# A new order for TensorE between the last mix of attention and the selection of tokens

### What is the reference?

```python
# layer 0: conv, conv, gate -> c3; q, k, v from c3; strictly causal softmax over 4096 tokens
c3 = c3 + (tile(atten, 8) @ W3 + b3)          # "mix"
x = x + c3                                    # T: the tokens, 4096 x 128
# layer 1
z = ln(t, eps=1e-5)
t = t + einsum('bts,bsd->btd', einsum('btd,bsd->bts', z, z), z)     # = z @ (z^T z), the Gram matrix G
z2 = ln(t, eps=1e-5)
logits = z2 @ gate_w.T + gate_b               # 64 experts
probs = softmax(logits, axis=tokens)
vals, idx = top_k(probs over tokens, 8)       # 8 tokens for each expert
pooled = sum_k z2[idx] * vals
h = gelu([pooled, 1] @ weight1); out = [h, 1] @ weight2
t = t + scatter_add(out * vals at idx)
```

### Which lines change?

The order of TensorE's queue from the last scores to the selection is new, and the other engines' queues follow it. Group 6's normalisation on ScalarE (`z`, `z_more`) moves behind the last exponentials, its Gram product behind the last values, and its transposes (`zt`) behind the last mix. `turn_raw(4)` moves from before the Gram product of group 7 to behind it. `lin(4)` moves ahead of `first_logits(3)`, and `lin(6)` and `lin(7)` ahead of `spread(1)`, `second_logits(2)` and `second_logits(3)`. A spread alternates between its two column halves, the last one is cut into halves, and the steps of `turn_out`, with waits of their own, lie between. The warm-up ahead of the selected probabilities has 12 products in place of 7. ScalarE copies the logits in another order, and GpSimd negates the mean behind the power instead of ahead of it.

```diff
@@ -50,7 +50,7 @@
 E, HID = 64, 512
 EQ = 4
 RING_BANKS = (2, 3, 4, 6, 7)
-LAST_BANKS = {("mh0", 7): 2, ("mh1", 7): 3, ("gram", 7): 6, ("zt", 7): 7}
+LAST_BANKS = {("gram", 6): 7, ("zt", 6): 6, ("mh0", 7): 2, ("mh1", 7): 3, ("gram", 7): 6, ("zt", 7): 7}
 ESL = 8
 BATCH = 4
 QUAD = 32
@@ -64,7 +64,7 @@
 VROW = 3 * 32
 
 
-WARM_START, WARM, WARM_OUT = 4, 7, 5
+WARM_START, WARM, WARM_OUT = 4, 12, 5
 HT = TOK // 2
 PAIRS = GROUPS // 2
 LOGIT_BANKS = (0, 1, 4, 5)
@@ -166,9 +166,11 @@
             beside[g][COPY_AT + MIX_LATER].append(("mix", g - 1))
         later = {"qkv": g + 2, "stack": g + 2, "v": g + 2, "ct": g}
         for name, part in PLACES.items():
+            if g == GROUPS - 1 and name in ("z", "gram"):
+                continue
             if name != "qkv" and 0 <= later.get(name, g - 1) < GROUPS:
                 place(g, part, (name, later.get(name, g - 1)))
-        if g:
+        if 0 < g < GROUPS - 1:
             place(g, Z_MORE, ("z_more", g - 1))
         if g + 2 < GROUPS:
             at = QKV_UNIT[g]
@@ -194,7 +196,7 @@
             if g and u == COPY_AT:
                 out += [("copy", g - 1)]
     g = GROUPS - 1
-    out += [("copy", g)]
+    out += [("z", g - 1), ("z_more", g - 1), ("copy", g), ("gram", g - 1)]
     out += [("mix", g), ("stats", g), ("z", g), ("gram", g)]
     return out
 
@@ -308,7 +310,9 @@
     uses = {"qkv": ("qk",), "v": ("v",), "fold": ("fold",), "mix": ("mh0", "mh1"), "ct": ("ct",),
             "gram": ("gram", "zt"), "gw": ("gw",)}
     for st in PLAN:
-        misc_order += [(k, st[1]) for k in uses.get(st[0], ())]
+        misc_order += [(k, st[1]) for k in uses.get(st[0], ()) if (k, st[1]) != ("zt", GROUPS - 2)]
+        if st == ("mix", GROUPS - 1):
+            misc_order.append(("zt", GROUPS - 2))
         if st[0] in ("max", "exp"):
             score_order.append(st)
         if st[0] in ("c1", "c2a", "c2b") and st[2] % HALF == HALF - 1:
@@ -585,7 +589,7 @@
         ORDER = [PAIRS * h + m for m in range(PAIRS) for h in range(2)]
         lin_ps, st2, mv2, ve2, pw2, rs2 = (signal(n) for n in (
             "lin_products", "ln2_stats", "ln2_mean_var", "ln2_var_eps", "ln2_rstd", "ln2_shift"))
-        z2_act, t1_out = signal("z2_of_scalar"), signal("t1_out")
+        z2_act, t1_out, neg2 = signal("z2_of_scalar"), signal("t1_out"), signal("ln2_mean_negated")
         raw_ps, raw_out, raw_used = (signal(n) for n in ("tokens_turned", "tokens_copied", "tokens_in_logits"))
         logit_ps, logit_copied, spread_ps, logit_out, top_out = (signal(n) for n in (
             "logit_products", "logits_copied", "rstd_spread", "logits_out", "pair_top8"))
@@ -952,10 +956,10 @@
                     mm.then_inc(mmm.sem, 1)
 
                 if g == GROUPS - 1:
+                    turn(("zt", g - 1), zr[:, :, :].rearrange("p t c -> p (t c)"))
                     for i in range(4):
                         turn_raw(i)
                     first_logits(0)
-                    turn_raw(4)
                     first_logits(1)
 
             def centre(g):
@@ -1019,7 +1023,8 @@
                         pe.wait_ge(z_out.sem, z_out.at(g))
                     mm = pe.matmul(bank[:, 0:C], zr[:, r, :], zr[:, r, :], start=(r == 0), stop=(r == NT - 1))
                 mm.then_inc(mmm.sem, 1)
-                turn(("zt", g), zr[:, :, :].rearrange("p t c -> p (t c)"))
+                if g != GROUPS - 2:
+                    turn(("zt", g), zr[:, :, :].rearrange("p t c -> p (t c)"))
 
             stages = {"ready": ready, "c1": c1, "c2b": lambda g, n: c2("c2b", g, n, 1),
                       "c2a": lambda g, n: c2("c2a", g, n, 0), "qkv": qkv, "max": max_scores, "fold": fold,
@@ -1076,29 +1081,31 @@
                                    skip_group_check=True)
                 mm.then_inc(logit_ps.sem, 1)
 
-            def spread(m):
-
-
+            def spread(m, halves=(0, 1)):
+
+
+                for h in halves:
+                    pe.wait_ge(pw2.sem, pw2.at(2 * m + h))
                 if m == 0:
                     pe.wait_ge(gg_out, 1)
                 elif m == 2:
                     pe.wait_ge(logit_out.sem, logit_out.at(0))
                 else:
                     pe.wait_ge(t1_out.sem, t1_out.at(5 + m // 2))
-                for h in range(2):
-                    pe.wait_ge(pw2.sem, pw2.at(2 * m + h))
-                    for r in range(NT):
+                for r in range(NT):
+                    for h in halves:
                         mm = pe.matmul(spread_bank(m)[E * h:E * h + E, 128 * r:128 * r + 128],
                                        rs[:, 2 * m + h, 1, r:r + 1].broadcast_to([128, E]), ident, start=(r == 0), stop=True,
                                        skip_group_check=True)
-                mm.then_inc(spread_ps.sem, 1)
+                if 1 in halves:
+                    mm.then_inc(spread_ps.sem, 1)
 
             def turn_out(n):
 
 
-                pe.wait_ge(t1_out.sem, t1_out.at(GROUPS - 1))
-                if n == 0:
-                    pe.wait_ge(logit_copied.sem, logit_copied.at(PAIRS - 1))
+                pe.wait_ge(t1_out.sem, t1_out.at(2 * n + 1))
+                if n < 2:
+                    pe.wait_ge(logit_copied.sem, logit_copied.at(n))
                 if n >= 2:
                     pe.wait_ge(logit_out.sem, logit_out.at((1, 3)[n - 2]))
                 for t in range(4 * n, 4 * n + 4):
@@ -1109,6 +1116,7 @@
                                        start=(t % 4 == 0), stop=False, skip_group_check=True)
                 mm.then_inc(t1_ps, 1)
 
+            turn_raw(4)
             turn_raw(5)
             lin(0)
             gate_gram()
@@ -1118,25 +1126,29 @@
             lin(2)
             first_logits(2)
             lin(3)
+            lin(4)
             first_logits(3)
             second_logits(0)
-            lin(4)
-            second_logits(1)
             spread(0)
             lin(5)
+            second_logits(1)
+            lin(6)
+            lin(7)
+            spread(1)
             second_logits(2)
-            lin(6)
-            spread(1)
             second_logits(3)
-            lin(7)
             spread(2)
-            spread(3)
-            for n in range(4):
-                turn_out(n)
+            turn_out(0)
+            spread(3, (0,))
+            turn_out(1)
+            spread(3, (1,))
+            turn_out(2)
+            turn_out(3)
 
 
             pe.wait_ge(s_fb, 64)
             pe.wait_ge(t1_out.sem, t1_out.at(GROUPS - 1))
+            pe.wait_ge(logit_copied.sem, logit_copied.at(PAIRS - 1))
             pe.matmul(ps[:, 7, :], xc[0:E, X_SEL:X_SEL + 128], fb1[:, :], start=True, stop=False, skip_group_check=True)
 
             stay_warm(WARM)
@@ -1392,10 +1404,16 @@
             def mix(g):
 
                 if g == GROUPS - 1:
-                    for i in range(5):
+                    copy_zt(g - 1)
+                    for i in range(4):
                         copy_raw(i)
 
             def turned(g):
+
+                if g != GROUPS - 2:
+                    copy_zt(g)
+
+            def copy_zt(g):
 
                 act.wait_ge(s_w3, 1)
                 act.wait_ge(mmm.sem, mmm.at(midx[("zt", g)]))
@@ -1425,6 +1443,7 @@
                 act.wait_ge(logit_ps.sem, logit_ps.at(m))
                 act.activation(p[:, GT * m:GT * m + GT], logit_bank(m), ACT.Copy).then_inc(logit_copied.sem, 1)
 
+            copy_raw(4)
             copy_raw(5)
             act.wait_ge(gg_ps, 1)
             act.activation(foldr[:, :], ps[:, 6, 0:E], ACT.Copy).then_inc(gg_out, 1)
@@ -1437,8 +1456,11 @@
                            scale=0.0).then_inc(pd_zero, 1)
             for n in range(GROUPS):
                 normalise(n)
-                if n in (1, 3, 4, 5):
-                    copy_logits(n - 2 if n > 2 else 0)
+                if n in (1, 3):
+                    copy_logits(n // 2)
+                if n == 5:
+                    copy_logits(2)
+                    copy_logits(3)
 
 
             act.wait_ge(s_most, 2)
@@ -1977,11 +1999,12 @@
                 mean, var = (mv[:, n, :, k:k + 1].rearrange("p t a -> p (t a)") for k in range(2))
                 pool_e.wait_ge(mv2.sem, mv2.at(n))
                 pool_e.sem_inc(s_held, 1)
-                pool_e.tensor_scalar(moved, mean, -1.0, None, ALU.mult)
                 pool_e.tensor_scalar(var_eps, var, EPS, None, ALU.add).then_inc(ve2.sem, 1)
                 pool_e.wait_ge(ve2.sem, ve2.at(n))
                 pool_e.tensor_tensor(power, var_eps, con[:, K_POW:K_POW + NT], ALU.pow).then_inc(pw2.sem, 1)
+                pool_e.tensor_scalar(moved, mean, -1.0, None, ALU.mult).then_inc(neg2.sem, 1)
                 pool_e.wait_ge(pw2.sem, pw2.at(n))
+                pool_e.wait_ge(neg2.sem, neg2.at(n))
                 pool_e.tensor_tensor(moved, moved, power, ALU.mult).then_inc(rs2.sem, 1)
```

### What did one profiled run look like?

The page is one execution under the profiler, slowest core; times in us unless marked ns, Lnnn a source line. Parts: engine busy times, 40 slices in busy tenths (PEclk is TensorE's granted clock), DMA queues, the critical chain, the costliest instruction groups (busy, mean ns, idle before and its releaser), DMA issues.

```text
span 359.9 us, 6422 instructions; the slowest of 8 cores (355.7 to 359.9 us)
## 1 busy us (share of the span) xinstructions
PE 333.6 (93%) x2388; PEld 242.5 (67%) x2388; DVE 250.0 (69%) x578; ACT 187.9 (52%) x335; POOL 100.7 (28%) x133
## 2 busy tenths in 40 slices
PE   0898999999999999999999998999999899798994
PEld 0487989899978988877856754655545576674222
DVE  2989978978797778588688789889321477691033
ACT  2478645526245445454545665666799477531001
POOL 6000054759593452322401211102010146300000
PEclk9999999999999999999999999999999999899999
DMA  7710110200001001001010029529500199459903
GB/s 134 248 65 3 36 39 7 86 2 0 3 0 32 0 2 29 2 1 32 0 31 0 2 97 283 235 84 288 242 2 1 43 309 353 153 188 304 328 3 117
DMA packets 8030, 34.02 MB, mean 95 GB/s; under 512 B 1344, under 2 KB 1984, under 8 KB 4800
## 3 DMA queue, kind: packets, MB, share of 16 engines
q1 hardware_dynamic: 8000, 33.62, 28.7%
HBM read 32.57 MB, written 1.05 MB: 93 GB/s over the span
## 4 chain that ended last, share of the span: by engine, by line
PE 66%; DVE 11%; issue 2%; ACT 1%; POOL 1%; DVEq 0%; POOLq 0%; ACTq 0%
PE ps L801 17%; PE ps L933 9%; PE ps L903 7%; PE ps L881 7%; PE ps L1182 4%; DVE mpart L1637 4%; PE ps L1007 3%; PE ps L1060 2%; PE ps L950 2%; PE ps L1020 2%; PE ps L1201 2%; PE ps L863 1%; PE ps L1091 1%; PE ps L1162 1%; PE ps L999 1%
## 5 line engine op out<-in xcount | busy, mean ns | idle before, releaser
L1352 ACT ACTIVATE ex<-ps 128x512 f32<-128x512 f32 (+1 forms) x136 | 74.2, 586 | 53.4 <-PE ps L903 42.7
L1637 DVE TENSOR_REDUCE mpart<-ps 128x1 f32<-128x512 f32 (+2 forms) x144 | 87.0, 639 | 21.0 <-PE ps L881 18.8
L801 PE MATMUL ps<-cp,w2s 128*128 128x256 f32 (+1 forms) x576 | 89.5, 291 | 0.8 <-DVE cp L1605 0.6
L801 PEld LDWEIGHTS ps<-cp,w2s 128*128 128x128 f32 x576 | 78.7, 189 | 12.3 <-issue 7.8
L881 PE MATMUL ps<-kst,qst 128*128 128x512 f32 (+2 forms) x144 | 55.4, 404 | 0.4 <-DVE qm L1660 0.2
L903 PE MATMUL ps<-qm,kst 128*128 128x512 f32 (+2 forms) x144 | 52.0, 394 | 0.8 <-DVE qm L1660 0.3
L933 PE MATMUL ps<-ex,vs 128*17 128x512 f32 (+2 forms) x288 | 38.2, 562 | 0.2 <-ACT ex L1352 0.2
L881 PEld LDWEIGHTS ps<-kst,qst 128*128 128x128 f32 x144 | 26.5, 189 | 14.1 <-ACT ex L1352 5.3
L801 PE MATMUL ps<-xp,w1s 128*128 128x256 f32 (+1 forms) x252 | 34.3, 287 | 0.8 <-DVE xp L1568 0.8
L903 PEld LDWEIGHTS ps<-qm,kst 128*128 128x128 f32 x144 | 25.9, 188 | 12.6 <-ACT ex L1352 6.9
L801 PEld LDWEIGHTS ps<-xp,w1s 128*128 128x128 f32 x252 | 31.9, 189 | 2.5 <-issue 2.0
(11 more groups left out here) (224 smaller groups left out, 552.4 us busy)
## 6 DMA issues: line engine op xcount, KB each, us to landing
wa<-in_f SPq DMA_DIRECT2D x11, 1024.0 KB, 13.3
late<-in_f SPq DMA_DIRECT2D x6, 1024.0 KB, 14.7
xn<-in_x_nat SPq DMA_DIRECT2D x8, 256.0 KB, 3.4
zt<-in_f SPq DMA_DIRECT2D x2, 1024.0 KB, 6.7
T<-in_f SPq DMA_DIRECT2D x2, 1024.0 KB, 8.0
z<-in_f SPq DMA_DIRECT2D x2, 1024.0 KB, 11.9
xi<-in_x_cm SPq DMA_DIRECT2D x6, 320.0 KB, 2.9
T<-in_w SPq DMA_DIRECT2D x1, 1152.0 KB, 11.2
```

The source lines that it names most:

```text
L801: mm = pe.matmul(acc[:, a, dst, :], w[:, wi, dy, form, lo:lo + C], x[:, xi_, src, form, :], start=(m == wi == xi_ == 0), stop=(m >= HALF - ...
L1352: act.activation(ex[:, n % ESL, 0:w], ring(("exp", g, u))[:, 0:w], ACT.Exp).then_inc(e_out.sem, 1)
L1637: dve.tensor_reduce(mpart[:, g % 2, r, c:c + 1], ring(st)[:, 0:w], AX.X, ALU.max).then_inc(smax.sem, 1)
```

### How long did it take before?

| | us |
|---|---|
| median of 3 runs | 361.37 (358.8 to 361.88) |
| profiled execution, its own time | 362.11 |
| its span, on the slowest core (core 2) | 359.9 |
| the other seven cores' spans | 355.7 to 356.9 |

### What was expected?

The prediction took TensorE's queue to bound the kernel. Its first term (0.8 us) and sooner last attention products put the last scaling at 310.1 instead of 313.1 us: 361.4 - 3.0 = 358.4 us, range 355.6 to 361.4 us.

### What happened to the run time?

Change in run time: -0.98%.

| | before | after |
|---|---|---|
| median, us | 361.28 | 358.10 |
| ratio of the times, 95% interval | | 0.9902 (0.9875 to 0.9929) |
| span of the profiled execution, slowest core, us | 359.9 | 356.5 |
| spans of the cores that started in time, us | 355.7 to 356.9 | 352.8 to 353.4 |

A forecast was written before the change was run, and what follows sets the result against it.

The forecast's parts named there:

- the place of the last attention products on TensorE: Last groups: with a spread and two gate products now behind the last attention product, statistics and powers come about 3 us sooner.
- First term: Before the first attention product: moving group 6's Gram products and four normalisations wins 0.8 of TensorE's 0.91 us idle time.
- The last power no longer ends the chain; TensorE becomes the limit again: Before the last scaling: VectorE's statistics are done near 305.6 us, so TensorE's queue sets the last scaling, about 310.1 us.
- sum of TensorE's queue: From 287.4 us without a gap: old work before the last two spreads done by 305.25 us, last scaling about 310.1 us.
- Interleaving the spreads: In TensorE's queue before the last spreads: two spreads alternating between the two column halves save 0.5 us.
- a half spread of 0.95 us: End of TensorE's sum before the last scaling: two half spreads at about 0.95 us each.
- The longer warm-up: Before the selected probabilities: it ends before the first of them do; in the slower case twelve products cost 1.5 us.
- Everything behind the last scaling unchanged: After the last scaling: VectorE's selection, pooling and the two expert stages stay unchanged, and their weights start no later.

### Why the prediction came out right, and which of its steps were wrong

The prediction gave 358.4 us (355.6 to 361.4), 3.0 us less than before. The measured medians are 361.28 and 358.10 us, ratio 0.9902 (0.9875 to 0.9929). That the sum came so close is in part luck: one size was too large, another too small by more, and one of its steps was wrong in kind. Stretches are given here between three marks on the same core: TensorE's last score product of layer 0, the start of the first attention product (`lin(0)`), and the start of the last scaling of logits (`scaled(3)`).

**The main cause is the place of the last attention products on TensorE.** Before, the last one, `lin(7)`, stood behind a spread of reciprocal deviations and two gate products that now come after it. VectorE waited 1.5 us for it, and the statistics and the powers of the last groups came late. With only the order of these products changed (and ScalarE's copies of logits with it), the last statistics ended 17.95 us after the first attention product in place of 20.52 us, and the last scaling of logits started at 21.72 us in place of 24.12 us, or 25.01 us on cores with a lowered clock. The whole change reaches 21.76 us. The time with the order alone was 0.9949 of the time before (0.9915 to 0.9983). The prediction had this mechanism, and its size was nearly right: it put the end of the last statistics 18.2 us after the first attention product (305.6 less 287.4 us), and 17.94 us was measured.

**First term, 0.8 us sooner at the first attention product: too large.** The marks give 0.25 us. The last mix comes 0.54 us sooner after the last score product (3.67 us in place of 4.21), but the stretch from it to the first attention product grows from 7.80 to 8.09 us. The prediction counted nearly all idle time of TensorE as won (0.91 us). In the changed kernel TensorE still idles 0.84 us there: 0.48 us for ScalarE's normalised tokens before group 6's Gram product, and 0.36 us for a copy behind the mix. With the part ahead of the first attention product alone the marks were the same (3.67 and 8.09 us) and the time 0.9994 of before (0.9955 to 1.0034).

**"The last power no longer ends the chain; TensorE becomes the limit again": wrong.** In the changed kernel GpSimd reaches the last statistics 1.2 us after they are ready, as it needs 2.1 to 2.3 us a group where VectorE delivers the last ones every 1.5 to 1.9 us, and TensorE waits for the last power. With GpSimd's negation left out and TensorE's work unchanged, the last scaling came 0.94 us sooner, at 20.82 us after the first attention product. And with the order of the attention products alone, where TensorE has no turned tokens before the last half spread and some 0.6 us less work in all, it came no sooner (21.72 us). The prediction compared VectorE's rate with TensorE's queue and took GpSimd's as free. It forecast 22.7 us from the first attention product to the last scaling (287.4 to 310.1 us); the runs show 21.76. Its sum of TensorE's queue was too long, which hid the error: it had the last whole spread start 17.35 us after the first attention product (304.75 less 287.4 us), and it starts at 16.32 us. With GpSimd's negation ahead of the power instead of behind it, the scaling stayed where it was (21.71 us): the power itself then starts later in its group, but the groups ahead of it are shorter.

**Interleaving the spreads: twice the size that was credited, and no gain in this stretch once the attention products come sooner.** The prediction took 0.5 us for two spreads whose column halves alternate. Each one takes 1.04 us on TensorE in place of 1.53 us, so two bring 1.0 us. Alone in the old kernel the interleaving did bring that: the scaling came at 23.16 us, 0.96 us sooner than 24.12 us. Together with the new order of attention products it brings nothing: 21.76 us with it, 21.72 us without. The Trainium skill, "TensorEngine Tiling (Array Packing)", section "Key Properties", says that different tiles can load weights and multiply in parallel. The trace agrees with that: 1.04 us alternating against 1.53 us half by half.

**The clock, a gain that was counted without being named.** In the kernel before, TensorE waited 1.50 and 0.87 us for the last two powers, and its granted clock then fell on half of the cores (0.67 from 309 to 312 us on core 0; 1.00 on core 1). On these cores the way from the last power to the last scaling took up to 2.13 us in place of 1.24 us. The prediction started from such a core and ended its sum with a half spread of 0.95 us, the length at full clock, with no reason why the clock should stay up. The changed kernel has 1.24 us on all eight, a further 0.6 to 0.9 us on the cores that had the lower clock. The new order of the attention products alone does that too; there TensorE waits 0.16 and 0.86 us, and the clock is 1.00 throughout. The Trainium skill, "TensorE: Matmul & The Clock Gate", section "Part 1: The HAM clock gate", says that the granted clock has two levels, 1.2 and 2.4 GHz. The traces fit it: full speed is 1.00, and the lowest stretch, 312 to 314 us on core 2 before, is at 0.50.

**The longer warm-up: it pays for the interleaving.** The prediction only asked whether 12 products would be in the way. They are not: TensorE still waits 1.26 us behind them. With 7 in the changed kernel it idled 2.39 us, the clock fell on five of eight cores, and on these the way from the last scaling to the first expert product took 1.1 to 1.4 us longer. The ratio was 0.9925 (0.9890 to 0.9960), which alone does not tell it from the changed kernel's. With the interleaving alone, and 7 products, six of eight cores lost 1.3 to 1.6 us there and the time stayed as it was (0.9993, 0.9955 to 1.0031).

**Everything behind the last scaling unchanged: right.** The first turned probabilities come 7.12 us, the first expert product 15.07 us and the second 30.46 us after it, before and after. The second expert weights were never late.

The parts add up: 0.25 us from the part ahead of the first attention product and 24.12 - 21.76 = 2.36 us from there to the last scaling make 2.6 us; on the cores with the lowered clock it is 0.25 + 3.25 = 3.5 us. These cores usually set the time before, and the medians fit them: they differ by 3.2 us over all executions, by 3.6 us among those in which no core starts some 3 us late, and by 3.4 us among those in which one does. The prediction's 3.0 us are 0.8 and some 2.2 us in place of these 0.25 and 3.25 us.

### What carries over to other kernels?

When a queue is rearranged so that a result comes sooner, follow the result through every engine behind it, with the time that each takes for one group. The slowest one can set the new end, even if it was hardly busy over the whole kernel: here GpSimd, 28% busy, with four small instructions a group. Two improvements that shorten the same wait do not add up: here 2.4 us and 1.0 us alone, and 2.4 us together. And work pulled forward leaves a gap behind it: look at what TensorE does in that gap, since the clock that falls there is paid for by the next stage.

### What was unexpected in the hardware?

- A power of 128x4 elements takes GpSimd 1.04 us, as much as five of the multiplications beside it (0.20 us), so a group of four such instructions takes 2.0 to 2.3 us. Without the negation, an instruction of 0.24 us, a group takes 1.58 us in place of 2.11.
- In one execution of one program the granted clock fell on some cores and not on others, behind the same idle time: on five of eight behind 2.39 us of idling with 7 warm-up products. With 12 products and 1.26 us of idling it fell on none. The price was not a fixed one: 0.6 to 0.9 us in the spread of the kernel before, 1.1 to 1.6 us in the pooling.
- Between near marks on the same core the stretches agree to 0.02 us over eight cores and several kernels (15.06 to 15.07 us from the last scaling to the first expert product, where the clock stayed up), while the times of whole executions leave intervals of 0.3 to 0.4%. Such marks told apart effects of 0.25 us that the times could not. A mark far back does not: from the first convolution product to the last mix the cores of the kernel before take 257.6 to 258.3 us.
- In about half of the executions (9 of 16 before, 7 of 13 after) one to three cores take some 3 us longer than the rest and set the time; in the profiled ones they start that much later. A median over few executions shifts with how many of them did.
